# Mamba-2 block with a quantized FFN on eight cores: the past through scores of C with past B in place of per-head states, with other orders of the work

**Profiler page.** The page is one execution under the profiler, slowest core; times in us unless marked ns, Lnnn a source line. Parts: engine busy times, 40 slices in busy tenths (PEclk is TensorE's granted clock), DMA queues, the critical chain, the costliest instruction groups (busy, mean ns, idle before and its releaser), DMA issues.

```text
span 461.5 us, 8651 instructions; the slowest of 8 cores (454.3 to 461.5 us)
## 1 busy us (share of the span) xinstructions
PE 433.2 (94%) x2914; PEld 238.6 (52%) x2914; DVE 377.9 (82%) x642; ACT 379.0 (82%) x610; POOL 370.3 (80%) x248
## 2 busy tenths in 40 slices
PE   2899989999999999999999999999999999759995
PEld 2364554564554554555555555555555554428682
DVE  3379997889888988997789778988888899866784
ACT  4589899799998988889989999999889988725351
POOL 6878779986879888698998699978997999954250
PEclk9999999999999999999999999999999999997998
DMA  7825943764484447154575354535553353175210
GB/s 211 292 70 173 258 129 100 253 180 133 142 269 140 136 130 232 53 175 153 180 238 172 113 162 149 189 118 174 173 184 108 130 177 98 45 193 185 91 50 23
DMA packets 24379, 71.33 MB, mean 155 GB/s; under 512 B 6147, under 2 KB 6957, under 8 KB 24336
## 3 DMA queue, kind: packets, MB, share of 16 engines
q1 hardware_dynamic: 24336, 70.78, 48.6%
HBM read 70.09 MB, written 0.67 MB: 153 GB/s over the span
## 4 chain that ended last, share of the span: by engine, by line
PE 72%; DVE 8%; ACT 6%; issue 5%; POOL 5%; DMA 3%; SPq 1%; POOLq 0%; ACTq 0%; DVEq 0%
PE bank L479 20%; PE bank L481 20%; PE bank L480 20%; PE bank L604 4%; DMA wst<-w_in 3%; DVE hid L1930 3%; POOL wr L2784 3%; ACT wr L1168 2%; PE bank L740 2%; PE bank L579 1%; PE bank L658 1%; PE bank L493 1%; PE bank L497 1%; PE bank L500 1%; POOL x L2800 1%
## 5 line engine op out<-in xcount | busy, mean ns | idle before, releaser
L2784 POOL TENSOR_TENSOR wr<-wst,wr 128x1024 bf16<-128x1024 f32 x104 | 223.3, 2166 | 27.7 <-ACT wr L1168 27.6
L1930 DVE SCALAR_TENSOR_TENSOR hid<-bank,cparam,hid 128x511 f32<-128x511 f32 (+2 forms) x192 | 141.2, 745 | 23.3 <-ACT hid L1197 19.8
L1168 ACT ACTIVATE wr<-wst 128x1024 bf16<-128x1024 f32 x104 | 106.1, 1052 | 5.1 <-DMA wst<-w_in 3.8
L479 PE MATMUL bank<-hT,wr 128*128 128x512 bf16 (+1 forms) x304 | 108.9, 363 | 1.3 <-DVE hid L1930 0.6
L480 PE MATMUL bank<-hT,wr 128*128 128x512 bf16 (+1 forms) x304 | 109.0, 362 | 0.0
L481 PE MATMUL bank<-hT,wr 128*128 128x512 bf16 (+1 forms) x304 | 108.9, 362 | 0.0
L2800 POOL TENSOR_TENSOR x<-x2f,x 128x512 bf16<-128x512 f32 x48 | 56.3, 1181 | 11.9 <-ACT x L1270 11.9
L1197 ACT ACTIVATE hid<-bank,cparam 128x512 f32<-128x512 f32 x64 | 49.6, 776 | 18.4 <-PE bank L481 12.9
L479 PEld LDWEIGHTS bank<-hT,wr 128*128 128x128 bf16 x304 | 29.7, 98 | 34.1 <-DVE hid L1930 3.2
L481 PEld LDWEIGHTS bank<-hT,wr 128*128 128x128 bf16 x304 | 29.7, 98 | 32.1
L480 PEld LDWEIGHTS bank<-hT,wr 128*128 128x128 bf16 x304 | 29.7, 98 | 28.9
(11 more groups left out here) (282 smaller groups left out, 948.8 us busy)
## 6 DMA issues: line engine op xcount, KB each, us to landing
wst<-w_in SPq DMA_DIRECT2D x72, 512.0 KB, 4.6
wst<-w_out SPq DMA_DIRECT2D x32, 512.0 KB, 4.5
fst<-wgu SPq DMA_DIRECT2D x8, 512.0 KB, 6.8
wst<-wgu SPq DMA_DIRECT2D x6, 512.0 KB, 4.2
fw<-sgu SPq DMA_DIRECT2D x4, 512.0 KB, 7.9
wst<-wdn SPq DMA_DIRECT2D x4, 512.0 KB, 5.6
fst<-wdn SPq DMA_DIRECT2D x3, 512.0 KB, 6.3
hid<-x SPq DMA_DIRECT2D x4, 256.0 KB, 4.3
```

The source lines that it names most:

```text
L479: pe.matmul(out_ap, a_hi, b_hi, start=first, stop=False)
L1168: act.activation(wr[:, 0, n % RS, :], wst[:, r % RW, :], ACT.Copy).then_inc(S["act_Wh"], 1)
L1930: dve.scalar_tensor_tensor(out=o, in0=src, scalar=cparam[:, g, i, 3 - d:4 - d], in1=o, op0=ALU.mult, op1=ALU.add).then_inc(S[("dve_tap1", ...
L2784: pool.tensor_tensor(wr[:, 1, n % RS, :], wst[:, RAW_AT["unit", n] % RW, :], wr[:, 0, n % RS, :], ALU.subtract).then_inc(S["pool_Wl"], 1)
```

**Timings so far.**

| what | us |
|---|---|
| time, median of 3 (lowest, highest) | 462.2 (461.59, 462.82) |
| profiled execution: span | 461.5 |
| spans of the eight cores | 454.3 to 461.5 |
| TensorE busy | 433.2 (94%) |
| ScalarE busy | 379.0 (82%) |
| VectorE busy | 377.9 (82%) |
| GpSimd busy | 370.3 (80%) |

**Computes.**

```python
h = x * rsqrt(mean(x * x) + EPS) * norm_w
gate, hBC, dt = split(h @ in_proj_w.T)          # 8192, 8192 + 2 * 8 * 128, 128
hid, B, C = split(silu(causal_conv(hBC)))       # 128 heads of 64; 8 groups of 16 heads; B, C: 128 per group
dt = softplus(dt + dt_bias)
A = -exp(A_log) * dt
# in chunks of 128 tokens, A_cs = cumsum(A) in the chunk
Y_diag = einsum('(C B^T * L), hid * dt')        # own chunk, L = exp(segsum(A)), causal
states = einsum('bclhn,bhcl,bclhp->bchpn', B, exp(A_cs[-1] - A_cs), hid * dt)
Y_off = einsum('bclhn,bchpn,bhcl->bclhp', C, states carried over chunks, exp(A_cs))
y = (Y_diag + Y_off + D * hid) * silu(gate)
y = groupwise_rms_norm(y) * gnorm_w
x1 = layernorm(x + (x + y @ out_proj_w.T))      # d_model 512
out = layernorm(x1 + ffn(x1))                   # gate, up 512 -> 1792, silu(gate) * up, down; 4 bit weights
```

**Modification.** The scores of C are formed with all four blocks of B at once, the three of the past beside the own one, in bank `bA`. The past's scores are split into a high part (ScalarE) and a low part (VectorE) in `gpast` and multiplied directly with the weighted tokens `x2`; the result is the past's output before the scaling with `ea`, for all heads of the group with the same scores. The states, their parts `sth`, the product of C with them, the transposes of B and the bf16 identity matrix that they used are gone. The orders in which TensorE, ScalarE, VectorE and GpSimd take their work are written anew.

```diff
-    identb = sb("identb", [P, P], BF16)
-    btok = sb("btok", [P, 2, PAST, P], BF16)
+    gpast = sb("g_past", [P, 2, PAST, P], BF16)
-    sth = sb("sth", [P, 2, GC], BF16)
...
+    def score_cols(c):
+        i = 0 if c == PAST else c + 1
+        return slice(i * P, (i + 1) * P)
...
             def scores(g):
...
-                    pe.wait_ge(S["pool_tri"], 4)
                     pe.wait_ge(S["dve_w"], PAST)
-                e, own = g % 2, slice(PAST * P, CH * P)
-                three(bA[:, 0:P], bT[:, e, 0, own], bT[:, e, 1, own], cT[:, e, 0, :], cT[:, e, 1, :])
-                toks = bA[:, P:4 * P].bitcast(BF16)
-                for part in range(2):
-                    for c in range(PAST):
-                        i = part * PAST + c
-                        mm = pe.transpose(toks[:, i * P:(i + 1) * P], bT[:, e, part, c * P:(c + 1) * P], identb[:, :])
+                e = g % 2
+                for c in range(CH):
+                    toks, o = slice(c * P, (c + 1) * P), bA[:, score_cols(c)]
+                    mm = three(o, bT[:, e, 0, toks], bT[:, e, 1, toks], cT[:, e, 0, :], cT[:, e, 1, :])
                 mm.then_inc(S["pe_X"], 1)
...
             def decay_logs(g, q):
...
                 if q == 1:
-                    pe.wait_ge(S["act_Bt"], g + 1)
+                    pe.wait_ge(S["act_Gh"], g + 1)
+                    pe.wait_ge(S["dve_Gl"], g + 1)
                     pe.wait_ge(S["dve_CB"], g + 1)
...
-            def states(g, half):
+            def y_past(g, half):
...
-                pe.wait_ge(S["act_Bt"], g + 1)
+                pe.wait_ge(S["act_Gh"], g + 1)
+                pe.wait_ge(S["dve_Gl"], g + 1)
...
                 for c in range(PAST):
-                    mm = three((bB if half else bA)[:, :], btok[:, 0, c, :], btok[:, 1, c, :], x2[:, 0, c, hs], x2[:, 1, c, hs],
+                    mm = three((bB if half else bA)[:, :], gpast[:, 0, c, :], gpast[:, 1, c, :], x2[:, 0, c, hs], x2[:, 1, c, hs],
                                first=(c == 0), last=(c == PAST - 1))
-                mm.then_inc(S["pe_St"], 1)
+                mm.then_inc(S["pe_Yo"], 1)
...
-            def y_from_state(g, half):
...
-                three((bB if half else bA)[:, :], cT[:, g % 2, 0, :], cT[:, g % 2, 1, :], sth[:, 0, hs], sth[:, 1, hs]
-                      ).then_inc(S["pe_Yo"], 1)
...
-            def b_tokens(g):
+            def past_scores_hi(g):
...
-                    act.wait_ge(S["pe_St"], 2 * g)
-                act.activation(btok[:, :, :, :].rearrange("p a c n -> p (a c n)"), bA[:, P:4 * P].bitcast(BF16), ACT.Copy
-                               ).then_inc(S["act_Bt"], 1)
+                    act.wait_ge(S["pe_Yo"], 2 * g)
+                act.activation(gpast[:, 0, :, :].rearrange("p c i -> p (c i)"), bA[:, P:CH * P], ACT.Copy).then_inc(S["act_Gh"], 1)
...
-            def state_hi(g, half):
...
-                act.activation(sth[:, 0, half * HALF:(half + 1) * HALF], (bB if half else bA)[:, :], ACT.Copy).then_inc(S["act_Sh"], 1)
...
-            def state_lo(g, half):
...
-                dve.tensor_tensor(sth[:, 1, hs], (bB if half else bA)[:, :], sth[:, 0, hs], ALU.subtract).then_inc(S["dve_Sl"], 1)
+            def past_scores_lo(g):
...
+                dve.wait_ge(S["act_Gh"], g + 1)
+                dve.tensor_tensor(gpast[:, 1, :, :].rearrange("p c i -> p (c i)"), bA[:, P:CH * P],
+                                  gpast[:, 0, :, :].rearrange("p c i -> p (c i)"), ALU.subtract).then_inc(S["dve_Gl"], 1)
...
```

The release of `x2` moves from the states (`pe_St`) to the past's output (`pe_Yo`), and that of `bT` and `cT` from the past's output to the scores (`pe_X`). As an example of the orders, TensorE's around the fourth item of the last-but-one group:

```diff
             item(g6, 2)
-            y_from_state(4, 1)
+            y_past(4, 1)
+            hid_tokens(g5, 4)
+            y_channels(4, 0)
             y_diag(4, 1)
-            hid_tokens(g5, 4)
             scores(g5)
             decay_logs(g5, 0)
-            y_channels(4, 0)
             item(g6, 3)
             item(g6, 4)
+            y_channels(4, 1)
             decay_logs(g5, 1)
             decay_logs(g5, 2)
+            hid_tokens(g5, 5)
+            project_out(4, 0)
             decay_logs(g5, 3)
-            y_channels(4, 1)
-            project_out(4, 0)
```

More of the change, by code:

```diff
@@ L271, in program @@
                  + [(x2f[:, :, :].bitcast(BF16), (S["pool_X2l"], 2 * PAST * G)), (mf[:, :, :].bitcast(BF16), (S["pool_Ml"], 4 * G))]
-                 + [(x2[:, :, c, :], (S["pe_St"], 2 * G)) for c in range(PAST)]
+                 + [(x2[:, :, c, :], (S["pe_Yo"], 2 * G)) for c in range(PAST)]
                  + [(v, (S["pe_Yd"], 2 * G)) for v in mh2])
@@ L848, in _ @@
             item(1, 3)
+            scores(0)
             hid_tokens(0, 4)
@@ L851, in _ @@
             item(1, 4)
+            hid_tokens(0, 3)
+            hid_tokens(0, 6)
             item(1, 5)
[L853 to L857, removed]
             decay_logs(0, 0)
@@ L861, in _ @@
             decay_logs(0, 3)
+            hid_tokens(0, 7)
+            item(1, 6)
             item(1, 7)
-            states(0, 0)
-            states(0, 1)
+            y_past(0, 0)
             item(1, 8)
             item(1, 9)
-            y_from_state(0, 0)
+            item(1, 10)
+            y_diag(0, 0)
             hid_tokens(1, 0)
-            item(1, 10)
+            y_past(0, 1)
+            item(1, 11)
+            item(2, 0)
             hid_tokens(1, 1)
[L871 to L874, removed]
+            item(2, 1)
             y_diag(0, 1)
             y_channels(0, 0)
-            item(2, 1)
-            decay_logs(1, 0)
             hid_tokens(1, 2)
             item(2, 2)
+            scores(1)
+            decay_logs(1, 0)
             hid_tokens(1, 4)
-            scores(1)
             item(2, 3)
@@ L886, in _ @@
             project_out(0, 0)
-            project_out(0, 1)
+            y_channels(0, 1)
             hid_tokens(1, 5)
-            y_channels(0, 1)
             decay_logs(1, 2)
             decay_logs(1, 3)
-            states(1, 0)
+            project_out(0, 1)
             item(2, 5)
@@ L904, in _ @@
             hid_tokens(2, 0)
-            y_from_state(1, 0)
-            states(1, 1)
             y_diag(1, 0)
-            hid_tokens(2, 1)
             item(2, 11)
+            hid_tokens(1, 7)
+            y_past(1, 0)
             item(3, 0)
             item(3, 1)
+            hid_tokens(2, 1)
+            y_past(1, 1)
+            item(3, 2)
             hid_tokens(2, 2)
-            y_from_state(1, 1)
-            item(3, 2)
-            item(3, 3)
             y_channels(1, 0)
             scores(2)
+            item(3, 3)
             item(3, 4)
+            hid_tokens(2, 4)
+            y_diag(1, 1)
+            item(3, 5)
             decay_logs(2, 0)
+            hid_tokens(2, 5)
             decay_logs(2, 1)
             decay_logs(2, 2)
[L922 to L925, removed]
             item(3, 6)
@@ L928, in _ @@
             y_channels(1, 1)
-            decay_logs(2, 3)
             project_out(1, 0)
             project_out(1, 1)
+            decay_logs(2, 3)
             hid_tokens(2, 3)
+            y_past(2, 0)
             project_out(1, 2)
+            item(3, 8)
             hid_tokens(2, 6)
-            states(2, 0)
-            item(3, 8)
+            y_diag(2, 0)
             item(3, 9)
             item(3, 10)
-            hid_tokens(2, 7)
-            y_diag(2, 0)
             hid_tokens(3, 0)
             project_out(1, 3)
-            y_from_state(2, 0)
+            hid_tokens(2, 7)
             item(3, 11)
@@ L946, in _ @@
             scores(3)
-            states(2, 1)
+            y_past(2, 1)
             hid_tokens(3, 1)
+            item(4, 1)
             hid_tokens(3, 2)
[L950 to L953, removed]
             y_diag(2, 1)
             decay_logs(3, 0)
+            item(4, 2)
+            hid_tokens(3, 4)
             decay_logs(3, 1)
-            item(4, 2)
+            y_channels(2, 0)
             item(4, 3)
+            y_channels(2, 1)
             decay_logs(3, 2)
-            y_channels(2, 1)
-            states(3, 0)
             item(4, 4)
@@ L978, in _ @@
             y_diag(3, 0)
+            project_out(2, 3)
+            item(4, 11)
+            item(g5, 0)
             hid_tokens(4, 0)
-            item(4, 11)
-            hid_tokens(3, 7)
-            item(g5, 0)
+            item(g5, 1)
             hid_tokens(4, 1)
+            scores(4)
+            y_past(3, 1)
+            y_channels(3, 0)
+            y_diag(3, 1)
             hid_tokens(4, 2)
[L985 to L990, removed]
             item(g5, 2)
@@ L999, in _ @@
             project_out(3, 0)
-            hid_tokens(4, 5)
             hid_tokens(4, 3)
             decay_logs(4, 3)
-            states(4, 0)
+            hid_tokens(4, 5)
             project_out(3, 1)
@@ L1046, in _ @@
             project_out(4, 3)
-            states(g5, 0)
+            item(g6, 9)
+            y_diag(g5, 0)
             hid_tokens(g5, 7)
-            item(g6, 8)
-            item(g6, 9)
+            item(g6, 10)
             hid_tokens(g6, 0)
-            item(g6, 10)
```

(295 more changed lines are left out.)

924 lines of the change are left out of this document (415 added, 509 removed).

**Outcome.** The edit saved 0.87% of the run time.

| | before | after |
|---|---|---|
| time, median of 7 (lowest, highest), us | 462.11 (461.33, 463.35) | 457.69 (456.69, 461.33) |
| ratio to before, 95% interval | | 0.9913 [0.9888, 0.9939] |
| profiled execution: span, us | 461.5 | 455.3 |
| spans of the eight cores, us | 454.3 to 461.5 | 450.7 to 455.3 |

What follows compares the result with a forecast made beforehand. TensorE was taken to bound the kernel where the change acts. The sum was 462.2 us before, minus 9.1 us of TensorE work, plus 0.5 us, giving 453.6 us, range 450.0 to 458.5 us.

Steps and rivals of the forecast that it cites:

- TensorE bounds the groups, and its saving counts: In the eight groups: 10.4 us of 512-column matmuls go, 1.3 us of small work comes; net 9.1 us off nearly one for one.
- ScalarE and VectorE get lighter and do not take over: Per group: ScalarE loses two 0.59 us copies, VectorE two 0.68 us subtractions against one of about 0.5 us; neither becomes limiting.
- The new orders lose about 0.5 us to waits: Rewritten engine orders: may expose waits the old orders hid, losing about as much as the last group's perhaps 0.5 us gain.
- a gain of 0.5 us in the last group: Last group: the chain of step state, copy, subtraction and product disappears, worth perhaps 0.5 us.
- The rival named: Scores' bank freed late, weighted tokens held longer: 1.6 us TensorE stall per group, 13 us added, about 466 us; slower: 0.05.

**Why the prediction was right about the direction and wrong about the size.**

**TensorE bounds the groups, and its saving counts: right.** The prediction took 10.4 us of 512-column matmuls away, added 1.3 us of small ones, and expected the 9.1 us that are left nearly one for one. The changed kernel with only one call moved, the split of the FFN's scales, into a gap of GpSimd, took 451.9 us, 2.2% less than the kernel before beside it (ratio 0.9777), 10.3 us of 462.7. That is the 9.1 us and 1.2 us more, which the runs do not divide further. From the first to the last group's output projection core 1 took 298.7 us in the kernel before and 289.7 us in that variant, so 9.0 us of it came off where the change acts. The other way round, 48 such matmuls put back into a variant that had waits of its own cost 7.5 us of their 10.4 us, the rest hiding in those waits and in a shorter half clock behind them. The size of this term was right.

**ScalarE and VectorE get lighter and do not take over: right for ScalarE, wrong for VectorE.** The counts and the durations came as read (0.49 and 0.55 us for the new copy and subtraction, eight each), and ScalarE's busy time fell by 10.7 us. VectorE's stayed at 377.9 us: 16 x 0.68 - 8 x 0.55 = 6.5 us went, and about as much came back in instructions that were held while GpSimd was busy. The split of the FFN's scales took 4.6 us more than before, and the split of its zero points, which the new orders also moved, 2.7 us more. Its two instructions before (tile view, core 1) and after (timeline of VectorE, core 5), with the row of TensorE behind them:

```profile
L2100 DVE CAST zs_hl<-zsc x1: 248/248/248, 186.0 to 186.0; 128x168 bf16<-128x168 f32 x1
L2102 DVE TENSOR_TENSOR zs_hl<-zsc,zs_hl x1: 333/333/333, 186.3 to 186.3; 128x168 bf16<-128x168 f32 x1
```

```profile
235.93 2.07 DVE L2051 CAST zs_hl<-zsc 128x168 bf16<-128x168 f32 x1
238.03 1.17 DVE L2053 TENSOR_TENSOR zs_hl<-zsc,zs_hl 128x168 bf16<-128x168 f32 x1
...
241.20 0.63 PE L650 MATMUL bank<-ident,yt 128*128 128x128 f32 x4 [1.17 <-DVE x2f L1928]
```

GpSimd ends an instruction at 237.88 and at 239.01 us there, 0.1 and 0.2 us ahead of the two ends of VectorE. So an engine that is idle for a tenth of the time and more can still be late at one place.

**The new orders lose about 0.5 us to waits: the step that failed.** The prediction set this loss against a gain of 0.5 us in the last group and still added 0.5 us to its sum; with the two cancelled it gives 453.1 us. The loss was 5.8 us from one call alone. The main cause of the measured outcome, 457.7 in place of some 452 us, is that call in VectorE's new order, the split of the FFN's scales into three bf16 parts. It stood where GpSimd worked without a gap, and each of its first three chained instructions ended only when an instruction of GpSimd ended. They took 1.23, 2.14 and 2.06 us, where the kernel before shows 0.24, 0.34 and 0.25 us. Behind them the weighting of tokens was late, a token bank stayed full, and TensorE stood idle for 3.28 us. On five of eight cores its clock was then at 1.2 GHz for 3.4 or 6.8 us, which costs half of that. On the two cores with 6.8 us the two losses are up to 6.7 us. Moving that call alone gave 5.8 us back (457.7 to 451.9 us by the medians of two sets of runs; 6.3 us by the ratios to the kernel before), and taking the split out altogether gave the same within the spread (452.8 us). Moved to another busy stretch of GpSimd in the changed kernel, the split again took 6.1 us, and the time was 460.6 us. The same call moved into a busy stretch of GpSimd in the kernel before, with nothing of the change, cost 9.7 us. The measured time lies inside the stated range of 450.0 to 458.5 us, but that is luck: nothing in the prediction spoke of such a call.

The Trainium skill, SBUF — State Buffer, section "Who interferes with whom", says that VectorE and GpSimd share a pair of ports under an exclusive lock held for a whole instruction, and that the other engine is blocked for that long. The same section of the Trainium skill names casts among the operations that can take the pair, and says that a VectorE instruction with two SBUF inputs contends with a GpSimd instruction that reads SBUF. The traces agree: the held instructions read SBUF alone, and their ends follow GpSimd's by 0.1 us. The weighting, with one input from PSUM, was never held (tile view of `x2f` after, core 5):

```profile
L1928 DVE TENSOR_TENSOR x2f<-bank,w_state x48: 673/680/693, 49.5 to 382.8; 128x512 f32<-128x512 f32 x48
```

**The rival named was the wrong one.** The prediction's way to a slower kernel was the scores' bank, freed only after a copy and a subtraction in series, and tokens held longer. No wait for either is among TensorE's waits in the changed kernel. Its larger ones are for VectorE to empty a token bank: 3.3 us once, and 2.1 us in two waits around 241 and 250 us, which stayed in the kernel of 451.9 us. The first of these two stands right behind the held split of the zero points. No run moves that split, so the cause of these waits is argued, not shown.

**Where the saving depended on the orders.** The new arithmetic in the old orders gained about 1.2 us only (ratio 0.9975, interval 0.9951 to 0.9998), with 8.0 us of waits of TensorE between 80 and 400 us against 3.9 us. So the orders were no side matter: with the new ones most of the saving arrived, and one call in them took more than half of it back. Other places for the new calls in the old orders were not tried. The prediction had both effects in one term of half a microsecond, with no row to bound it. The whole diff showed that call in its new place, some 22 us earlier, and the trace before shows GpSimd busy there without a gap from 109.2 to 118.8 us (timeline, core 1):

```profile
109.16 2.14 POOL L2784 TENSOR_TENSOR wr<-wst,wr 128x1024 bf16<-128x1024 f32 x1 [4.25 <-ACT wr L1168]
111.26 1.17 POOL L2800 TENSOR_TENSOR x<-x2f,x 128x512 bf16<-128x512 f32 x1
112.38 2.14 POOL L2784 TENSOR_TENSOR wr<-wst,wr 128x1024 bf16<-128x1024 f32 x1
114.48 1.16 POOL L2800 TENSOR_TENSOR x<-x2f,x 128x512 bf16<-128x512 f32 x1
115.60 1.16 POOL L2791 TENSOR_TENSOR mh<-mf,mh 128x512 bf16<-128x512 f32 x1
116.71 2.13 POOL L2784 TENSOR_TENSOR wr<-wst,wr 128x1024 bf16<-128x1024 f32 x1
```

**The end of the kernel gave nothing, where the prediction had perhaps 0.5 us.** On core 6 the last matmul of the output projection starts at 403.7 us before and at 399.7 us after, 4.0 us earlier, but the span is shorter by 2.8 us only. Two subtractions of VectorE in the FFN took 2.93 and 2.05 us there instead of 1.22 us, at times when GpSimd was busy, from 421.2 to 423.3 us and from 427.0 to 429.2 us (timeline of VectorE, core 6):

```profile
421.49 2.93 DVE L2043 TENSOR_TENSOR wr<-wst,wr 128x1024 bf16<-128x1024 f32 x1
...
428.20 2.05 DVE L2043 TENSOR_TENSOR hid<-fst,hid 128x1024 bf16<-128x1024 f32 x1
```

It looks like the same cause, but no run isolates it. It stays open.

**What to carry to other kernels.**

When a diff rewrites an engine's order, lay VectorE's calls that work on SBUF alone against GpSimd's busy stretches before trusting the sum of removed work: a chain of short ones can pay one GpSimd instruction for each link (1.5 us became 6.1 us here with three links held, and 7.7 us with five). Work taken off the bounding engine makes the others denser (GpSimd 266.65 of 300 us from 80 to 380 us on core 6 before, 279.16 us in the kernel of 451.9 us), so gaps that used to hide such a chain close, and a call put back beside its old neighbour may miss them. And a wait of TensorE like the 3.3 us here is to be priced with the half clock behind it, up to 3.4 us more.

**What the runs showed of the hardware that was not expected.**

- One idle time of 3.3 us of TensorE was followed by half clock on five of eight cores (3.4 us on three, 6.8 us on two), one of 5.1 to 5.4 us on all eight (3.4 us on two, 6.8 us on six), one of 6.5 us on all eight for 6.8 us. In the kernel before and in the one with the split in a gap, with no wait above 1.4 us there, no core left full clock between 30 and 380 us.
- A cast of 168 columns took from 0.24 us (GpSimd idle) to 2.19 us (GpSimd in an instruction of about 2.1 us), so its duration here tells of GpSimd's instruction and not of its own size.
